# Starting the first attention on two turned groups, and moving the first routing's scores into the shared expert's first group

### What is the reference?

```python
h = tok(x)                                   # shifted patches, layer norm over 3840 features, projection
h = h + attn0(layernorm(h))                  # 12 heads of 16, softmax over the image's 36 tokens
# ffn0: two shared experts and 2 of 16 routed ones
x = layernorm(h)
g, u = x @ shared_wg[s], x @ shared_wu[s]    # s = 0, 1; hidden 768
shared_out = mean_s((silu(g) * u) @ shared_wd[s])
logits = x @ gate_w.T                        # (tokens, 16)
w, idx = top_k(softmax(logits), 2);  w = w / (sum(w) + 1e-8)
routed_out = sum over the two chosen experts e of w_e * (silu(x @ wg[e]) * (x @ wu[e])) @ wd[e]
h = h + shared_out + routed_out
h = h + attn1(layernorm(h))                  # 12 heads of 64
h = h + ffn1(layernorm(h))                   # 2 of 8 experts
```

### Which lines change?

Two things are changed.

First attention: TensorE waits for the first group's turned tiles only, projects tile 0 and turns group 1 behind it (into other banks of PSUM, two tiles a bank). Group 2 is normalised by VectorE and ScalarE in the first cycles of the attention, and its tiles 8, 9 and 10 are turned one a cycle in cycles 1 to 3. ScalarE's square root for group 2 now stands behind the first exponentials.

First routing: the scores' matmuls stand behind the six gate and up chunks of the shared expert's first group, and `choose` beside that group's down products. The count of the choices (`count_choices`) moves from the middle of the first group to the middle of the second, and the four stages behind it from chunks 1 to 4 to chunks 9 to 12. The routing's two exponentials move from ahead of the shared expert to behind its first six chunks.

```diff
             for t in range(NT):
                 tile(t)
...
                 if t == 7:
                     turn(0, GROUPS[0])
-            turn(0, GROUPS[1])
-            turn(0, GROUPS[2])
 
             def attention0():
                 a, ng = A[0], GROUPS_OF
+                pe.wait_ge(n_xt, len(GROUPS[0]))
...
+                def late_turn(g):
+
+                    t = GROUPS[2][g - 1]
+                    pe.wait_ge(a["ctx"], g)
+                    turn(0, [t])
...
                 project_qk(0)
+                turn(0, GROUPS[1])
+                pe.wait_ge(t_h, NT)
                 for g in range(-1, NT):
                     if g < NT - 1:
                         scores(g + 1)
+                    if 1 <= g <= len(GROUPS[2]):
+                        late_turn(g)
                     if g < NT - 2:
                         project_qk(g + 2)
...
-                def shared_expert(e, extra=None):
+                def shared_expert(e):
...
                             n += 3
-                            if extra and n == 3:
-                                extra()
+                            if n == 3 * HC // 2:
+                                pe.wait_ge(m["dne"], len(GROUPS[0]))
+                                count_choices()
                         pe.wait_ge(m["mul"], n)
-                        if extra and gi == 0:
-                            pe.wait_ge(m["idx"], 1)
+                        if n == HC:
+                            logits()
+                        if n == 2 * HC:
+                            pe.wait_ge(m["based"], 1)
                         for j, t in enumerate(tiles):
+                            if ny == 1:
+                                pe.wait_ge(m["ex"], 1)
                             if ny % NT >= 2:
                                 pe.wait_ge(m["dne"], ny - 1)
...
-            evacuate_turned(0, GROUPS[1])
-            root(6, GROUPS[2])
-            normalised(GROUPS[2], 3)
-            evacuate_turned(0, GROUPS[2])
...
                 for q in range(2):
                     take_qk(0, q)
+                evacuate_turned(0, GROUPS[1])
                 for g in range(-1, NT):
+                    if g == 0:
+                        root(6, GROUPS[2])
+                        normalised(GROUPS[2], 3)
                     if g >= 0:
                         for i in range(ng):
                             split_probs(g, i)
+                    if 1 <= g <= len(GROUPS[2]):
+                        evacuate_turned(0, [GROUPS[2][g - 1]])
...
+                        if n == HC:
+                            exponentials_of_choice()
...
-            finish_tiles(GROUPS[2], 5)
-            split_turned(0, GROUPS[1])
-            normalise_group(GROUPS[2], 6)
-            split_turned(0, GROUPS[2])
...
+                token_roots(GROUPS[2], 5)
                 for q in range(2):
                     take_qk(0, q)
+                scale_tiles(GROUPS[2])
+                split_turned(0, GROUPS[1])
                 for g in range(-1, NT):
...
+                    if 1 <= g <= len(GROUPS[2]):
+                        split_turned(0, [GROUPS[2][g - 1]])
...
+                    if g < 0:
+                        tile_statistics(GROUPS[2])
+                        normalise_group(GROUPS[2], 6)
...
                 stages = [add_up, place_experts, place_tokens, weigh]
+                stages_from = 3 * HC // 2
...
                             n += 1
-                            if 1 <= n <= len(stages):
-                                stages[n - 1](l)
+                            if 0 <= n - stages_from < len(stages):
+                                stages[n - stages_from](l)
+                        if n == HC:
+                            choose(l)
...
-                choose(l)
                 if l == 0:
                     shared_expert(0)
                     dve.wait_ge(m["dne"], NT)
                 else:
+                    choose(1)
```

More of the change, by code:

```diff
@@ L309, in program @@
     s_const_set, s_zfill, s_setup, s_weff = sem("s_const_set"), sem("s_zfill"), sem("s_setup"), sem("s_weff")
-    s_const_ps, s_crow, s_crep = sem("s_const_ps"), sem("s_crow"), sem("s_crep")
+    s_crow, s_crep = sem("s_crow"), sem("s_crep")
     t_in = sems("t_in", 4)
@@ L322, in program @@
     M = [{n: sem(f"m{l}_{n}") for n in m_names + (("hot", "ids", "tok", "whot", "wts", "cols", "put") if l else
-                                                  ("scat", "comb", "ydone", "gup", "silu", "mul", "dnp", "dne"))}
+                                                  ("based", "scat", "comb", "ydone", "gup", "silu", "mul", "dnp", "dne"))}
          for l in range(2)]
@@ L434, in program, with turned @@
     TURN = ((KD, KD), (128, HALF), (128, HALF), (128, HALF))
-    TURN_BANKS = (range(4, 8), range(4), range(4), range(4))
+    LATE = 2 * G
+    def turned(i, t):
+        if i:
+            return t % 4, 0
+        if t in GROUPS[0]:
+            return 4 + t, 0
+        return (6 + (t - 4) // 2, t % 2 * LATE) if t in GROUPS[1] else (6, LATE)
     def in_group(i, x):
@@ L675, in _ @@
                     sum_of_columns(c // 2 - 1)
-            mm.then_inc(s_const_ps, 1)
+            mm.then_inc(s_crep, 1)
             for c2 in (2, 3):
@@ L699, in turn @@
             def turn(i, tiles=range(NT)):
-                banks = len(TURN_BANKS[i])
                 for t in tiles:
                     pe.wait_ge(n_xn, NT * i + t + 1)
-                    if t >= banks:
-                        pe.wait_ge(n_xt, NT * i + t + 1 - banks)
+                    if t >= 4 and (i or t in GROUPS[1]):
+                        pe.wait_ge(n_xt, NT * i + (t - 3 if i else 4))
                     w, step = TURN[i]
+                    bank, o = turned(i, t)
                     for c in range(2):
-                        mm = nc.tensor.transpose(ps[:w, TURN_BANKS[i][t % banks], c * G:(c + 1) * G],
+                        mm = nc.tensor.transpose(ps[:w, bank, o + c * G:o + (c + 1) * G],
                                                  xn[:, t, c * step:c * step + w], ident[:G, :G])
@@ L731, in project_qk @@
                 def project_qk(g):
+                    if g >= GROUPS[1][0]:
+                        pe.wait_ge(n_xt, g + 1)
                     for q in range(2):
@@ L771, in turn_maxima @@
                     pe.wait_ge(a["max"], g + 1)
+                    if g == 0:
+                        pe.wait_ge(n_xt, GROUPS[1][-1] + 1)
                     wait_from(pe, a["ve"], g)
@@ L788, in mix @@
                     wait_from(pe, a["ctx"], g)
+                    if 1 <= g <= len(GROUPS[2]):
+                        pe.wait_ge(n_xt, GROUPS[2][g - 1] + 1)
                     for n in range(HEADS):
@@ L937, in experts, with logits @@
                 pe.wait_ge(s_gate_split, 2)
[L939 to L945, removed]
+                def logits():
+                    for t in range(NT):
+                        for c in range(2):
+                            rows = slice(HALF * c, 128)
+                            mm = product(ps[:G, 6, t * E:(t + 1) * E],
+                                         [x[rows, c, t * G:(t + 1) * G] for x in (xh, xl)],
+                                         (gh[l][rows, c, :], gl[l][rows, c, :]), c == 0, c == 1)
+                    mm.then_inc(m["lgp"], 1)
                 def count_choices():
@@ L980, in shared_expert @@
                             for q in range(HC):
-                                mm = nc.tensor.matmul(ps[:G, 6 + ny % 2, 0:D], hsh[:, q, j * G:(j + 1) * G],
+                                mm = nc.tensor.matmul(ps[:G, 7 - ny % 2, 0:D], hsh[:, q, j * G:(j + 1) * G],
                                                       wd[:, 0, q, :], start=q == 0, stop=q == HC - 1)
@@ L987, in experts @@
                     pe.wait_ge(s_shared_split, PIECES)
-                    shared_expert(0, count_choices)
+                    shared_expert(0)
                 else:
+                    logits()
                     count_choices()
@@ L1114, in _ @@
                     turn(2)
-                pe.wait_ge(n_xt, NT * (2 * l + 1))
+                    pe.wait_ge(n_xt, 3 * NT)
                 (attention0, attention1)[l]()
@@ L1147, in evacuate_turned @@
             def evacuate_turned(i, tiles=range(NT)):
-                banks = len(TURN_BANKS[i])
                 for t in tiles:
-                    act.wait_ge(n_tp, NT * i + t + 1)
+                    act.wait_ge(n_tp, NT * i + t + 1 + (i == 0 and t in GROUPS[1] and t % 2 == 0))
                     w = TURN[i][0]
+                    bank, o = turned(i, t)
                     nc.scalar.mul(xh[:w, :, t * G:(t + 1) * G],
-                                  ps[:w, TURN_BANKS[i][t % banks], 0:2 * G].rearrange("p (c t) -> p c t", c=2), X_SCALE
+                                  ps[:w, bank, o:o + 2 * G].rearrange("p (c t) -> p c t", c=2), X_SCALE
                                   ).then_inc(n_xh, 1)
@@ L1188, in _ @@
             square(10)
```

(52 more changed lines are left out.)

### Where does the old version spend its time?

How to read it: one execution, slowest core, us unless ns; L and a number is a source line. 1 busy time by engine, 2 the same in 40 slices (tenths; PEclk the granted TensorE clock), 3 DMA queues, 4 the chain that set the end, 5 groups by cost and what they waited for, 6 DMA issues and landing times. The chain is left out here.

```text
span 804.5 us, 20255 instructions
## 1 busy us (share of the span) xinstructions
PE 668.0 (83%) x8001; PEld 562.6 (70%) x8001; DVE 482.0 (60%) x1102; ACT 336.2 (42%) x666; POOL 151.8 (19%) x159
## 2 busy tenths in 40 slices
PE   3995799857898899999988848999998615999992
PEld 1694799854566799999956636888887514676772
DVE  2687488765533554555414474877875574877760
ACT  1253466431122544454411123544553212776761
POOL 3223000000560000000055000000000006186854
PEclk9997999857898999999999958999998555999997
DMA  7756400030323787888531000000000135576623
GB/s 167 225 166 242 148 3 4 3 88 1 96 68 114 182 229 228 225 239 230 166 89 54 1 0 2 11 6 11 11 10 5 50 85 129 141 181 161 168 32 69
DMA packets 38367, 81.26 MB, mean 101 GB/s; under 512 B 7767, under 2 KB 19279, under 8 KB 38278
## 3 DMA queue, kind: packets, MB, share of 16 engines
q1 hardware_dynamic: 29046, 65.19, 29.1%
q0 software_dynamic: 9248, 15.03, 7.3%
HBM read 65.75 MB, written 15.32 MB: 101 GB/s over the span
## 5 line engine op out<-in xcount | busy, mean ns | idle before, releaser
L1622 DVE SCALAR_TENSOR_TENSOR shared<-wraw,shared 128x768 f16<-128x768 f32 x75 | 71.4, 954 | 13.5 <-ACT shared L1203 12.4
L1203 ACT ACTIVATE shared<-wraw 128x768 f16<-128x768 f32 x75 | 62.6, 838 | 17.8 <-DMA wraw<-e_wa 17.4
L1039 PE MATMUL ps<-wd,hb 128*96 128x192 f32 x384 | 66.2, 329 | 0.7 <-ACT ysb L1374 0.7
L1039 PEld LDWEIGHTS ps<-wd,hb 128*96 128x96 f32 x384 | 61.1, 163 | 3.4 <-issue 3.4
L592 POOL DMA_INDIRECT big<-slots,slot_i x22 | 21.8, 992 | 177.6 <-SPq L534 171.1
L1339 ACT ACTIVATE silu<-ps 128x432 f32<-128x432 f32 (+1 forms) x36 | 17.9, 501 | 85.8 <-PE ps L413 81.3
L981 PE MATMUL ps<-wd,big 128*108 128x192 f32 x264 | 44.4, 328 | 8.6 <-DVE big L1954 8.6
L630 POOL DMA_INDIRECT slots<-work,tok_out x24 | 44.2, 1840 | 35.5 <-issue 22.8
L606 POOL COPY tok_in<-tok_of 108x3 uint32<-108x3 uint32 (+1 forms) x9 | 7.4, 821 | 227.6 <-DVE tok_of L1922 227.6
L981 PEld LDWEIGHTS ps<-wd,big 128*108 128x108 f32 x264 | 42.5, 173 | 11.1 <-DVE big L1954 11.1
L583 POOL DMA_INDIRECT slots<-xn,slot_i x22 | 23.8, 1081 | 139.1 <-DVE slot_i L1881 132.7
(11 more groups left out here) (304 smaller groups left out, 2213.0 us busy)
## 6 DMA issues: line engine op xcount, KB each, us to landing
wraw<-e_wa SPq DMA_DIRECT2D x48, 288.0 KB, 3.6
wd<-e_wd SPq DMA_DIRECT2D x24, 576.0 KB, 5.7
wraw<-e_wa SPq DMA_DIRECT2D x48, 192.0 KB, 3.7
slots<-zero POOLq DMA_DIRECT2D x11, 576.0 KB, 9.2
wraw<-e_wa SPq DMA_DIRECT2D x48, 96.0 KB, 4.5
big<-w SPq DMA_DIRECT2D x4, 907.5 KB
shared<-xcol SPq DMA_DIRECT2D x7, 408.4 KB
xg<-slots SPq DMA_DIRECT2D x16, 144.0 KB, 5.4
```

Of the source, the lines that this page charges most:

```text
L1039: mm = nc.tensor.matmul(ps[:BT[l], 7, j * D:(j + 1) * D], hb[:, s, o:o + BT[l]], wd[:, s, q, :], start=q == 0, stop=q == HC - 1)
L1203: nc.scalar.mul(wah[s][:, p, :], wraw[:, p, :], W_SCALE).then_inc(B[l]["wh"], 1)
L1622: nc.vector.scalar_tensor_tensor(out=wal[s][:, p, :], in0=wraw[:, p, :], scalar=W_SCALE, in1=wah[s][:, p, :], op0=ALU.mult, op1=ALU.subtra ...
```

### How fast was the old version?

| what | value |
| --- | --- |
| time, median of 3 (lowest, highest) | 811.82 us (806.68, 812.39) |
| the profiled execution's own time | 806.38 us |
| its span | 804.5 us |
| mean granted clock of TensorE | 0.90 |
| busy: PE, weight loads, DVE, ACT, POOL | 668.0, 562.6, 482.0, 336.2, 151.8 us |
| granted clock, 70 to 80, 80 to 90, 90 to 150 us | 0.53, 0.78, 1.00 |
| granted clock, 160 to 190, 190 to 200, 200 to 210 us | 0.50, 0.99, 0.66 |
| idle of PE before group 2 is turned, at 78.31 us | 7.24 us, released by ACT's `xn` |
| idle of PE in the shared expert's first group | 2.30 us at 197.60, 3.13 us at 202.00, 1.68 us at 209.18 |
| a table load of ScalarE (at 90.07 and at 188.80 us) | 1.28 us |
| the routing scores' matmuls | 178.19 to 186.41 us |
| first scatter issued, the rows of the first block loaded | 207.44 us, issued at 238.99 us |

### What was predicted before the run?

Where the change acts no engine is full; chains through TensorE, VectorE and ScalarE set the pace. The terms -4.5 + 6.5 were summed to +2 us, with 813.0 us predicted, range 804 to 821.

### What happened to the run time?

Slower: a run takes 1.6% more time than it did.

| what | before | after |
| --- | --- | --- |
| time, median of 4 (lowest, highest) | 812.07 us (806.68, 812.39) | 823.57 us (820.17, 828.95) |
| ratio, 95% interval | | 1.0165 (1.0124 to 1.0205) |
| the profiled execution, its span | 806.38, 804.5 us | 821.75, 819.9 us |
| mean granted clock of TensorE | 0.90 | 0.891 |

The kernel became slower, by 11.5 us in the medians. The ratio is worked out from all timed runs, so it isn't the quotient of the two medians (1.014); its interval says 1.2 to 2.1% slower. Where the profiled pair's 15.4 us of span lie is read from TensorE's rows, the event of each line in us from the start of the span. The scores of a tile are the first products of its attention; the time from one tile's scores to the next tile's is a cycle. The mixing product (probabilities times values) is the last of a tile.

The account below looks back on a forecast made before the run.

Parts of the forecast that it names:

- 4.5 us gained in the first attention: First attention's start: the first projection can come up to 10.9 us forward, part is given back, 4.5 us gain expected.
- 6.5 us lost in the routing: First routing: routed blocks start about 6 us later, perhaps 7 with the falling clock; entered as +6.5 us.
- the scatter becomes the last wait: Ahead of the first routed block: slot_i at about 225 us plus 35 us for scatters and row loads gives 260.
- The length of the routing's chain: First routing: scores to 196 us, downs to 205.5, half of group 1 to 211, stages 14.3, slot_i about 225.
- the shared expert would gain and lose about as much: Shared expert: TensorE gains in group 0, its chunks taking about 14 us, but waits about 8 us in group 1.
- 10.9 us: First attention: the most the first projection can come forward, from 80.64 us to group 0's split at 69.74.
- the items that it lists: First attention, given back: 1.0 us low halves, 1.5 three transposes, about 2.5 root and normalising, two table loads of 1.28.
- its sum of +2 us: Whole kernel: -4.5 us in the attention and +6.5 us in the routing, within 1%.
- The cost of ScalarE's root for group 2: Attention's cycle 0: root and normalising ahead of the probabilities, about 2.5 us, with two more table loads of 1.28 us.
- The rival named in the forecast: Whole kernel: 1.2 GHz through more of group 0 and routed blocks, start's gain given back; 821 us; over 1% slower: 0.21.

### Why was the prediction wrong?

The forecast was 813.0 us, 804 to 821, from 4.5 us gained in the first attention and 6.5 us lost in the routing. Measured: 823.57 us, 1.0165 times the time before (1.0124 to 1.0205). In the profiles the attention gained nothing (its last product at 163.41 us instead of 163.46), and the first routed block came 9.3 us later. So the step that failed is the gain of 4.5 us; the loss was foreseen in kind and set 2.8 us too low.

The main cause of the slower kernel is the scatter. The change puts the routing's stages behind chunks 9 to 12 of the first shared expert, so that slot_i, the rows to which GpSimd scatters the tokens, is written 21.2 us later (227.66 us instead of 206.44). GpSimd's 22 scatters, 31.2 us from then to the end of the last before the change and 31.8 after, had ended under the shared expert. They now end at 259.4 us, 5.8 us after its last product, and the first routed block waits 9.62 us for its rows. The routing's part of the change alone took 1.0145 times the time before (1.0062 to 1.0229), with the same wait of 9.63 us; with 10 of the 22 scatters alone the changed kernel went back to 1.0016 times (0.9983 to 1.0048), and the wait was gone.

Point by point:

- **That the scatter becomes the last wait, held.** The forecast had slot_i at 225 us, the rows at 260, the first block 6 us late; measured were 227.7, 263.2 and 9.3 us.
- **The length of the routing's chain was mis-sized, by 2.7 us.** The routing's scores (the matmuls with the gate's weights) were to take about 4 us at the full clock; they took 6.67 (8.29 before). The granted clock stood at 1.00 when they began, and fell while they ran. The windows of the changed kernel (PE busy, granted clock, DMA share, GB/s):

```profile
192.00:194.00 2.00, 2.00 (x28) 1.00 0.00 0
194.00:196.00 2.00, 2.00 (x20) 0.63 0.00 0
196.00:198.00 2.00, 2.00 (x18) 0.50 0.00 0
198.00:200.00 2.00, 2.00 (x8) 0.50 0.00 0
```

- **That the shared expert would gain and lose about as much, held.** Its first group's chunks took 11.9 us instead of 21.1, free of stages. But the second group waits 9.65 us for the stages, where the forecast had about 8, the down products of either group took 9.6 and 9.9 us instead of 8.05, in part at half the clock, and the scores lie in between. Its last product ended 1.0 us later than before.
- **The 4.5 us gained in the attention failed outright: it was nothing.** The start was right (first scores 11.7 us earlier). Of its 10.9 us the forecast gave back 6.4, which isn't the sum of the items that it lists: they come to 5.0 us without the two table loads and to 7.6 with both, so to a gain of 5.9 or 3.3 us. (Nor does its sum of +2 us give 813.0: from 811.8 it gives 813.8.) None of these is what was measured: all was given back by the sixth scores, the five cycles taking 11.9, 10.0, 8.0, 6.7 and 9.5 us instead of 7.7, 6.3, 6.3, 6.3 and 7.4. The attention's half alone took 0.9981 times the time before (0.9943 to 1.0019).
- **What the forecast had missed there.** First, a pause of TensorE of 2.60 us in mid-stream at 78 us, when the DMA engines are filled by eleven DMAs that zero the rows which the scatters write later. Before the change TensorE stood idle there anyway, 7.24 us for group 2. With this zeroing held back the first cycle of a kernel with the attention's half of the change alone fell from 12.3 to 8.9 us. Second, the clock: behind stops of 2.60 and 3.13 us the granted clock was 0.74 between 80 and 100 us, where it had been 0.89, and the 36 products of a projection took 2.9, 2.9 and 3.3 us in the second, third and fifth cycles instead of 1.9. That these stops brought the clock down is argued from their order. The wait of 1.37 us for the context, ahead of the turning of tile 10, is a small third.
- **The cost of ScalarE's root for group 2 was about right.** The forecast had 2.5 us and two table loads of 1.28; measured were 3.7 us from the exponentials to the probabilities, one load included, and the second load of 1.28 behind. Moved ahead of the first exponentials, it took 2.7 us less in the second cycle. With the root early and the zeroing late, the attention's half alone reached 0.9909 times the time before (0.988 to 0.9938), its last product 5.1 us earlier: with what the early start collides with out of the way, this kernel beat the one before. How much of that the late zeroing would give without the early start was not run.
- **The rival named in the forecast, 821 us, came near in number and was half right in kind.** It had the first cycles give back the whole head start, and they did. It also had the clock stay at 1.2 GHz through more of the shared expert's first group and the routed blocks, and that didn't happen: the group's chunks took 11.9 us where the forecast had 14, and from the first routed block to the turning ahead of the second attention passed 216.2 us, 217.4 before. The larger part of the loss is the scatter.

Left open: with 10 of the 22 scatters the time from the attention's last product to the first routed block was 5.2 us shorter in the profiles (the wait itself 8.3 us shorter, with the shared expert slower in that execution), and the whole kernel 1.5% (12 us) faster by the timed runs. Runs of one kernel spread over 8 to 11 us (the attention's half alone ran from 803.19 to 814.0), and the profile shows why in one place only, the clock of the second attention. So I don't settle how the 11.5 us split beyond the 9.3 that the first block shows.

### What carries over to other kernels?

Work that hangs on a late producer needs its whole chain costed before the producer is moved: here some 35 us of scatters and loads were free only as long as they began 35 us before the shared expert's end. A stage that is started early moves into what fills the idle time it replaces; look at what the DMA queues do in that stretch, and at which function tables ScalarE has to change for it. When two removals each help in the same cycle, measure them together: they may hide one another.

### What did the runs show of the hardware?

TensorE was busy without a break from 191.5 to 198 us, behind a wait of 1.44 us, with products of 16 columns, and its granted clock fell from 1.00 to 0.50 in that stretch. Before the change, the same products ran at 0.50 for 8.3 us, busy without a break too; the clock read 0.99 from 190 us on, when products of 432 columns had begun at 186.4 us. So the same 66 products took 6.67 us in one place and 8.29 us in the other, and neither at the full clock throughout.

A burst of DMA (6.3 MB of zeroing, share 1.02 from 70 to 80 us) stopped TensorE for 2.5 to 2.8 us at the same product in the four traces of kernels that had both the early start and the early zeroing, and in neither of the two with the zeroing held back. A 16 KiB packet of an instruction queue lay inside each of the four stops; held back, the same packet came 6.4 us earlier. A later burst of the same size brought no wait of that kind over 0.7 us.
